# Reading the softplus sum of a selective scan from PSUM, with two rings of two in place of four slots

## What was changed

The product `dx` and, in the front of window 1 (the second warm-up window), the running sum `ss` read the softplus sum from its PSUM bank, with `no_log` (a column of zero) as the scalar. The bank is freed by `dx` instead of by `D`. In the front of window 1 the copy `D` is gone. From the front of window 2 on, dt lives in slots 0 and 1 of `dt`, the product in slots 2 and 3, each reused two tiles later, with waits on the stores that read them. The slots of the tables move: `dx` comes up to six steps earlier, `sm1` to `sm3` two later.

```diff
@@ -107,10 +107,10 @@
     tiles = [(i, b + 6 * i) for i in range(NT)]
     return (((at, "xp"), *[(s - (1 if i else 0), f"dt{i}") for i, s in tiles], *[(s + 6, f"sm{i}") for i, s in tiles]),
             ((b, "XP"), *[(s + 4 + k // 2, f"{x}{i}") for i, s in tiles for k, x in enumerate("ARE")],
-             *[(s + 6, f"L{i}") for i, s in tiles], *[(s + 13, f"D{i}") for i, s in tiles]),
+             *[(s + 6, f"L{i}") for i, s in tiles], *(() if warm else [(s + 12, f"D{i}") for i, s in tiles])),
             (*[(s + 4, f"d{i}") for i, s in tiles],
-             *([(s + 11, f"ss{i}") for i, s in tiles] if warm else ()),
-             *[(s + (12 if warm else 17), f"dx{i}") for i, s in tiles]))
+             *([(s + 8, f"ss{i}") for i, s in tiles] if warm else ()),
+             *[(s + (9 if warm else 11), f"dx{i}") for i, s in tiles]))
 
 
 
@@ -142,21 +142,21 @@
 POOL_2 = table(*CONV_2[2])
 
 
-PE_SOFT = ((25, "dt0"), (29, "dt1"), (30, "sm0"), (33, "dt2"), (34, "sm1"), (37, "dt3"), (38, "sm2"), (42, "sm3"),
+PE_SOFT = ((25, "dt0"), (29, "dt1"), (30, "sm0"), (33, "dt2"), (36, "sm1"), (37, "dt3"), (40, "sm2"), (44, "sm3"),
            (45, "z0"), (48, "z1"), (50, "z2"), (53, "z3"))
 ACT_SOFT = (*[(31 + 4 * i, f"A{i}") for i in range(NT)], *[(31 + 4 * i, f"R{i}") for i in range(NT)],
             *[(32 + 4 * i, f"E{i}") for i in range(NT)], *[(33 + 4 * i, f"L{i}") for i in range(NT)],
-            *[(38 + 4 * i, f"D{i}") for i in range(NT)], (51, "Z0"), (54, "Z1"), (57, "Z2"), (59, "Z3"), (61, "SZ"))
+            *[(37 + 4 * i, f"D{i}") for i in range(NT)], (51, "Z0"), (54, "Z1"), (57, "Z2"), (59, "Z3"), (61, "SZ"))
 PE_3 = table(*CONV_3[0], (18, "xp"), *PE_SOFT)
 ACT_3 = table(*[x for x in CONV_3[1] if x[1] != "SX"], (SILUS, "SX"), (23, "XP"), *ACT_SOFT)
 POOL_3 = table(*CONV_3[2])
 PE_FULL = table((-5, "x0"), (-2, "c0"), (2, "x1"), (4, "c1"), (6, "x2"), (9, "c2"), (12, "x3"), (15, "c3"), (22, "xp"), *PE_SOFT)
 ACT_FULL = table((1, "X0"), (5, "V0"), (7, "X1"), (10, "V1"), (12, "X2"), (16, "V2"), (18, "X3"), (22, "V3"), (22, "SX"),
                  (29, "XP"), *ACT_SOFT)
-DVE_FULL = table(*[(31 + 4 * i, f"d{i}") for i in range(NT)], *[(40 + 4 * i, f"dx{i}") for i in range(NT)])
+DVE_FULL = table(*[(31 + 4 * i, f"d{i}") for i in range(NT)], *[(36 + 4 * i, f"dx{i}") for i in range(NT)])
 POOL_FULL = table((3, "hs0"), (3, "hl2"), (7, "hs1"), (7, "hl3"), (11, "hs2"), (15, "hs3"), (19, "hl0"), (23, "hl1"))
 POOL_LAST = only(POOL_FULL, lambda name: name not in ("hl0", "hl1"))
-EMPTIED_BY = {"x": "X", "c": "V", "z": "Z", "d": "R", "s": "D", "k": "K"}
+EMPTIED_BY = {"x": "X", "c": "V", "z": "Z", "d": "R", "k": "K"}
 
 
 PROJ_PE, PROJ_ACT = {7: 0, 11: 1, 14: 2, 17: 3}, {13: 0, 17: 1, 20: 2, 22: 3}
@@ -430,6 +430,12 @@
         def soft_d(f, i):
             return zs[:, 0, i, :] if f.at == 0 else h[:, JUNK + 3, :] if f.at <= WARM else zs[:, f.buf, 3, :]
 
+        def dt_slot(f, i):
+            return dt[:, i if f.at < WARM else i % 2, :]
+
+        def dtx_slot(f, i):
+            return dt[:, i if f.at < WARM else 2 + i % 2, :]
+
         def front_bank(w, name):
 
             kind, i = name[0], int(name[-1]) if name[-1].isdigit() else 0
@@ -523,11 +529,11 @@
                     sp.dma_start(a["to_end_d"][f.buf, i], to_end[:, i, :]).then_inc(s_kept_dt[i], 16)
                 else:
                     sp.wait_ge(s_act, FRONT.act_at(f, f"D{i}"))
-                    sp.dma_start(a["dt_d"][f.buf, i], dt[:, i, :]).then_inc(s_kept_dt[i], 16)
+                    sp.dma_start(a["dt_d"][f.buf, i], dt_slot(f, i)).then_inc(s_kept_dt[i], 16)
 
             def keep_dtx(f, i):
                 sp.wait_ge(s_dve, FRONT.dve_at(f, f"dx{i}"))
-                sp.dma_start(a["dtx_d"][f.buf, i], dt[:, i, :]).then_inc(s_kept[i], 16)
+                sp.dma_start(a["dtx_d"][f.buf, i], dtx_slot(f, i)).then_inc(s_kept[i], 16)
 
             def load_spread(f, i):
 
@@ -624,14 +630,12 @@
                         load_b(n)
                     load_spread(w, 3)
                     if n:
-                        keep_dt(n, 0)
-                        keep_dt(n, 1)
-                        keep_dtx(n, 0)
+                        keep_both(n, 0)
+                        keep_both(n, 1)
+                        keep_dtx(n, 2)
                         keep_dt(n, 2)
-                        keep_dtx(n, 1)
                         load_spread(n, 0)
                         keep_dt(n, 3)
-                        keep_dtx(n, 2)
                         load_front(n)
                         keep_dtx(n, 3)
                 if n and not n.warm:
@@ -707,12 +711,18 @@
                         op = nc.scalar.activation(soft_e(f, i), ps, ACT.Abs)
                     elif kind == "R":
 
-                        if f.at:
-                            act.wait_ge(s_kept[i], 16 * f.at)
-                        op = nc.scalar.activation(dt[:, i, :], ps, ACT.Relu)
+                        if f.at == 1:
+                            act.wait_ge(s_kept[i], 16)
+                        elif f.at == WARM:
+                            act.wait_ge(s_kept[i % 2], 16 * WARM)
+                        elif i < 2:
+                            act.wait_ge(s_kept_dt[i + 2], 16 * f.at)
+                        if f.at >= WARM and i >= 2:
+                            act.wait_ge(s_kept_dt[i - 2], 16 * (f.at + 1))
+                        op = nc.scalar.activation(dt_slot(f, i), ps, ACT.Relu)
                     elif kind == "D":
 
-                        op = nc.scalar.activation(dt[:, i, :], ps, ACT.Identity, bias=no_log[:, 0:1])
+                        op = nc.scalar.activation(dt_slot(f, i), ps, ACT.Identity, bias=no_log[:, 0:1])
                     elif kind == "X":
 
                         if i >= 2:
@@ -797,7 +807,9 @@
                     if x is units[1] and e == 0:
 
                         act.wait_ge(s_crow, 16 * len(WINDOWS))
-                        act.wait_ge(s_kept[NT - 1], 16 * len(WINDOWS))
+                        for i in range(NT):
+                            act.wait_ge(s_kept_dt[i], 16 * len(WINDOWS))
+                            act.wait_ge(s_kept[i], 16 * len(WINDOWS))
 
                     ps = x.up[e // 2 % len(x.up)]
                     op = nc.scalar.activation(x.hid[:, e, :], ps[:, (e % 2) * UNIT:(e % 2 + 1) * UNIT],
@@ -1022,19 +1034,32 @@
 
                     if f.at == 0:
                         dve.wait_ge(s_dve, FRONT.dve_at(f, f"t{i}"))
+                        each, more = dt[:, i, ::-1], zero
+                    else:
+                        dve.wait_ge(s_pe, FRONT.pe_at(f, f"sm{i}"))
+                        dve.wait_ge(s_kept_dt[i], 16 * f.at)
+                        each, more = front_bank(f, f"sm{i}")[:, ::-1], no_log
+                    op = nc.vector.tensor_tensor_scan(to_end[:, i, 0:T][:, ::-1],
+                                                      each, more[:, 0:1].broadcast_to([P, T]), 0.0,
+                                                      ALU.add, ALU.add)
+                elif f.at == 0:
+
+                    dve.wait_ge(s_dve, FRONT.dve_at(f, f"ss{i}"))
+                    op = nc.vector.tensor_tensor(dt[:, i, :], xc[:, f.buf, i, :], dt[:, i, :], ALU.mult)
+                else:
+
+                    if f.warm:
+                        dve.wait_ge(s_pe, FRONT.pe_at(f, f"sm{i}"))
                     else:
                         dve.wait_ge(s_act, FRONT.act_at(f, f"D{i}"))
-                        dve.wait_ge(s_kept_dt[i], 16 * f.at)
-                    op = nc.vector.tensor_tensor_scan(to_end[:, i, 0:T][:, ::-1],
-                                                      dt[:, i, ::-1], zero[:, 0:1].broadcast_to([P, T]), 0.0,
-                                                      ALU.add, ALU.add)
-                else:
-
-                    if f.warm:
-                        dve.wait_ge(s_dve, FRONT.dve_at(f, f"ss{i}"))
-                    else:
-                        dve.wait_ge(s_kept_dt[i], 16 * (f.at + 1))
-                    op = nc.vector.tensor_tensor(dt[:, i, :], xc[:, f.buf, i, :], dt[:, i, :], ALU.mult)
+                    if f.at == WARM and i < 2:
+                        dve.wait_ge(s_kept[i + 2], 16 * WARM)
+                    elif f.at > WARM and i < 2:
+                        dve.wait_ge(s_kept[i + 2], 16 * f.at)
+                    elif f.at >= WARM:
+                        dve.wait_ge(s_kept[i - 2], 16 * (f.at + 1))
+                    op = nc.vector.scalar_tensor_tensor(dtx_slot(f, i), front_bank(f, f"sm{i}")[:, :], no_log[:, 0:1],
+                                                        xc[:, f.buf, i, :], ALU.add, ALU.mult)
                 op.then_inc(s_dve, 1)
 
             def gate(w, i):
@@ -1285,6 +1310,8 @@
                     of, was = users[-1]
                     if of.at == 0 and was[:2] == "dt":
                         pe.wait_ge(s_dve, FRONT.dve_at(of, f"t{was[2]}"))
+                    elif was[0] == "s":
```

(3 more changed lines are left out.)

## What the kernel has to compute

```python
xc = silu(conv(xi) + conv_b)
dt = softplus(x_dbl[..., :16] @ dt_W.T + dt_b)
for t in range(L):
    h = exp(dt[t] * A) * h + (dt[t] * xc[t]) * B[t]     # 512 channels x 16 states
    y[t] = sum_n(h * C[t])
```

## Baseline

| | |
|---|---|
| time, median of 3 runs | 836.76 us (834.73 to 839.29) |
| span of the profiled execution, slowest core | 831.3 us |
| VectorE busy over the span | 688.6 us (83%) |
| GpSimd busy | 558.3 us (67%) |
| TensorE busy | 602.5 us (72%) |
| ScalarE busy | 481.6 us (58%) |
| 370 to 500 us (in the scanning windows): VectorE / GpSimd busy | 119.0 / 115.3 of 130 us |
| 75 to 245 us (warm-up): VectorE / ScalarE / GpSimd busy | 145.1 / 123.1 / 118.5 of 170 us |
| `dx`, line 1037 | 24 times, 53.0 us; shortest 0.68, median 2.88, longest 3.28 us |
| `ss`, line 1028, in the window from 75 us | 4 times, 6.96 us; shortest of all 1.21, longest 3.32 us |
| `d`, line 1005, in the scanning windows | 12 times, median 0.417, longest 1.183 us |

### One profiled run, no edit

One profiled execution on the slowest core, in us unless ns is written; L12 is line 12 of the kernel. 1 busy time (PEld: TensorE's weight loads), 2 busy tenths in 40 slices (PEclk: granted clock), 3 DMA queues, 4 the chain that ended last, 5 costly groups with the idle time before them and its releaser, 6 DMA issues. The chain is left out here.

```text
span 831.3 us, 6730 instructions; the slowest of 8 cores (824.1 to 831.3 us)
## 1 busy us (share of the span) xinstructions
PE 602.5 (72%) x1796; PEld 264.9 (32%) x1796; DVE 688.6 (83%) x965; ACT 481.6 (58%) x849; POOL 558.3 (67%) x220
## 2 busy tenths in 40 slices
PE   6897888995936685688766598676356458696994
PEld 2242333432301221133221133121023234263884
DVE  1478986788898899898999898999899998895446
ACT  3359758885775654766664667664553346630353
POOL 0038658666699977899977799977896547781000
PEclk9798999996967688798789699698568588586998
DMA  4249649334503316222414122414232002000000
GB/s 121 94 152 270 207 146 304 136 144 183 215 0 127 142 44 213 97 114 102 158 49 165 49 114 101 155 52 153 86 115 101 0 1 101 0 1 1 13 14 25
DMA packets 23132, 88.67 MB, mean 107 GB/s; under 512 B 3291, under 2 KB 4837, under 8 KB 15542
## 3 DMA queue, kind: packets, MB, share of 16 engines
q1 hardware_dynamic: 23094, 88.24, 30.5%
HBM read 74.20 MB, written 14.03 MB: 106 GB/s over the span
## 5 line engine op out<-in xcount | busy, mean ns | idle before, releaser
L930 POOL TENSOR_TENSOR p<-h,c_rows 128x2048 f32<-128x2048 f32 x63 | 285.6, 4534 | 93.4 <-DVE h L1212 91.6
L917 POOL TENSOR_TENSOR u_pool<-dtx_s,b_rows 128x1024 f32<-128x1024 f32 (+1 forms) x96 | 266.5, 2779 | 49.1 <-DVE h L1200 45.3
L1212 DVE TENSOR_TENSOR_SCAN h<-da_vec,state,u_vec 128x512 f32<-128x512 f32 x128 | 163.8, 1280 | 13.2 <-ACT da_vec L839 0.9
L839 ACT ACTIVATE da_pool<-dt_s,a_neg 128x512 f32<-128x512 f32 x224 | 151.1, 685 | 24.6 <-DVE h L1200 23.5
L1212 DVE TENSOR_TENSOR_SCAN h<-da_pool,state,u_pool 128x512 f32<-128x512 f32 x128 | 156.9, 1261 | 5.8 <-ACT da_pool L839 5.8
L839 ACT ACTIVATE da_vec<-dt_s,a_neg 128x512 f32<-128x512 f32 x160 | 113.8, 716 | 17.9 <-DVE h L1212 17.4
L1182 DVE TENSOR_TENSOR u_vec<-b_ps,dtx_s 128x512 f32<-128x512 f32 x144 | 99.2, 689 | 21.4 <-ACT b_ps L755 13.4
L1487 PE MATMUL y<-p,fold 128*32 128x512 f32 x504 | 78.3, 700 | 37.4 <-POOL p L930 37.4
L1354 PE MATMUL fb<-x_t,fw 128*128 128x512 f32 x128 | 67.2, 650 | 12.0 <-DMA fw<-in_fw 7.3
L1200 DVE SCALAR_TENSOR_TENSOR h<-da_pool,u_pool 128x512 f32<-128x512 f32 x96 | 61.9, 684 | 13.3 <-ACT da_pool L839 9.6
L743 ACT COPY state<-h 128x4 f32<-128x4 f32 x62 | 12.1, 195 | 97.8 <-DVE h L1212 97.7
(11 more groups left out here) (293 smaller groups left out, 937.2 us busy)
## 6 DMA issues: line engine op xcount, KB each, us to landing
dtx_s<-dtx_d SPq DMA_DIRECT2D x24, 1024.0 KB, 8.4
dt_s<-dt_d SPq DMA_DIRECT2D x16, 1024.0 KB, 5.5
dt_s<-to_end_d SPq DMA_DIRECT2D x8, 1026.0 KB, 8.1
b_rows<-bc SPq DMA_DIRECT2D x6, 1024.0 KB, 5.7
dtx_d<-dt_and_rows SPq DMA_DIRECT2D x24, 256.0 KB, 2.9
dt_d<-dt_and_rows SPq DMA_DIRECT2D x16, 256.0 KB, 2.2
c_rows<-bc SPq DMA_DIRECT2D x16, 256.0 KB, 4.0
x_t<-in_x_t SPq DMA_DIRECT2D x6, 512.0 KB, 4.7
```

The lines of the kernel that those rows point to most:

```text
L839: nc.scalar.activation(out, src, ACT.Exp, scale=a_neg[:, w.dir, s:s + 1]).then_inc(s_exp, 1)
L917: nc.gpsimd.tensor_tensor(u_pool[:, at:at + many, :], dtx_s[:, i % 2, 4 - many:4, :], b_rows[:, w.buf, q:q + 1, :].broadcast_to([P, many, ...
L930: nc.gpsimd.tensor_tensor(p[:, to:to + 4, :], h[:, at:at + 4, :], c_rows[:, q:q + 1, :].broadcast_to([P, 4, T]), ALU.mult).then_inc(s_mul, 1)
L1212: nc.vector.tensor_tensor_scan(h[:, s % RING, :], da, u, state[:, w.dir, s:s + 1], ALU.mult, ALU.add).then_inc(s_scan, 1)
```

## Timing with the edit

New time over old: 1.009, so slower.

The kernel after took 844.0 us (median of 4 runs, 842.41 to 869.91), the kernel before 838.0 us in the same comparison (834.73 to 862.21); the ratio is 1.009 (95% interval 1.0051 to 1.0129). The change made the kernel 0.9% slower. The profiled execution of after has a span of 840.6 us on its slowest core, against 831.3 us.

A forecast was written before the change was run, and what follows sets the result against it. VectorE was taken to bound the four scanning windows, over 90% busy, with GpSimd waiting on its scans. The sum was 836.8 - 26 (scanning windows) - 5 (warm-up) + 2 (waits) = 808 us, 8 times in 10 between 797 and 822.

The forecast's parts named there:

- The product drops from 2.2 us to about 0.7: VectorE's product of xc and dt, reading the sum from PSUM, takes about 0.7 us each instead of 2.2 us.
- Each product inside a scanning window gives 2.2 us: Four scanning windows: 2.2 us less for each of 12 products, 26 us, nearly all on the path.
- Against it, 2 us: Loss of 2 us: softplus sums await the product, ScalarE awaits dt stores, e+1-1 may meet a busier GpSimd.
- The warm-up windows give 5 us: Two warm-up windows: cheaper products and running sums save 9 us, 5 counted because VectorE idles behind ScalarE.
- The strongest way to be slower: Rings delay ScalarE's Relu and the product, exponentials late, 2.5 us for each of 20 tiles: 845 us; chance of slower 0.04.

## Review

### Why the prediction was wrong

The prediction was 808 us (797 to 822), 3.4% faster; the kernel took 844.0 us and became 0.9% slower (ratio 1.009, 1.0051 to 1.0129).

**The main cause, shown:** the product of xc and dt now reads the PSUM bank of the softplus sum, and so holds it. There is one bank for these sums, and the next tile's sum (5.4 to 6.5 us of TensorE) can't start until the product is done, while the terms e+1-1 and ln(1+e) of the tile after wait for that sum, since their slots are read by it. This was shown with two variants of the kernel after in which the product reads dt from SBUF again. They differ in one wait: whether ScalarE's copy frees the bank, as before the change, or VectorE's product. The first took 832.95 us, the second 859.11: 26.2 us, about the size of the whole gain that was forecast. (The kernel before took 833.55 us in that series. The product had both inputs in SBUF and took 2.4 and 1.45 us in the mean, so its hold is somewhat longer than that of the kernel after.) With the terms of odd tiles in two more slots, so that they no longer wait for that sum, and the product still reading PSUM, the kernel took 824.55 us, 0.9845 of the kernel before.

TensorE's clock fell along with it. In the three windows measured the sum of the second tile took 3.70 us at a granted clock of 1.00 before the change and 5.46 us at 0.68 in the mean after it. The one moved wait alone turned 3.70 us into 6.04. So the held bank makes the sums start late and run longer; what each of the two costs was not isolated.

Point by point:

- *The product drops from 2.2 us to about 0.7.* Right: 0.73 us each, VectorE busy 23.5 us less over the span. The Trainium skill, page "SBUF — State Buffer", section "Who interferes with whom", says that a VectorE instruction with two SBUF inputs contends with a GpSimd instruction that reads SBUF, while one with at most one SBUF input, outside the two-port modes, does not. The trace agrees: 2.88 us in the median with both inputs in SBUF, 0.73 with one in PSUM.
- *Each product inside a scanning window gives 2.2 us, as a group with one lasted 9.47 us and one without it 6.79.* The size was right where the product does not stand ahead of a sum that is needed soon: a scanning window has 16 groups of four steps, numbered 0 to 15, and group 12, which holds the last product after the change and held one before, fell from 9.5 to 6.9 us. Group 13 fell from 10.1 to 7.0, but for another reason: its product moved to an earlier group, and with dear products in the new slots it took 7.0 us as well. Groups 8 to 11 rose by 0.9, 3.7, 2.2 and 1.1 us. Two group lengths of a kernel say what an instruction costs there, and not what happens when its release order changes.
- *Against it, 2 us for sums that wait for the product instead of the copy, and for an e+1-1 that may meet a busier GpSimd.* **This is the step that failed.** Both effects were named and put at 2 us together, with no row behind the figure; they took more than the cheaper products and the earlier slots gave. The clock of the sums was no term at all. e+1-1 ran in a gap: in the kernel before it started 0.17 us ahead of GpSimd's 4.6 us product and took 0.40 us. In the kernel after it comes 0.6 to 2.3 us late, falls behind that product and takes 2.5 to 4.3 us in the third and fourth tile of each window; the 12 of the three windows rose from 6.9 to 25.0 us. With an instruction of the same form in its place that reads PSUM (the term is then left out), the late instruction took 0.69 us, and the kernel was 1% faster than after the change. The page of the Trainium skill named above counts `tensor_scalar` among the operations that can take the pair of SBUF ports that VectorE shares with GpSimd, and says that issue order decides who blocks; the two traces agree, 0.40 us just ahead of GpSimd and 4.26 us just behind it.
- *The warm-up windows give 5 us.* They gave none: 84.0 and 81.6 us for 80.3 and 82.5, 2.8 us more together. The running sum now reads the bank of the softplus sum too and takes 1.22 us each, but VectorE idles 7.1 us before the four of them, waiting for TensorE. ScalarE's relu, which waited for no store before, waits 1.1 to 5.0 us a core for stores in the second of these windows. Which part of the loss is the bank, which the stores and which the new slots was not isolated.
- *The strongest way to be slower: the rings of two, by their waits on stores and on ScalarE's copy, 845 us.* The time came close to it, the reason is another: with rings, slots and store waits kept and the bank freed by the copy, the kernel took 832.95 us, not above the kernel before (833.55). The figure of 845 does not follow from its own terms either: 2.5 us for each of 20 tiles are 50 us.

### What to carry to other kernels

An operand moved from SBUF to PSUM lengthens the life of a bank, so before the saving is counted, follow who waits for that bank next and how far ahead of need it is now; with a single bank, the copy that looks redundant is what lets the next tile start. The engine that is kept waiting can lose twice: here TensorE's sums started late and then ran at a lower granted clock as well. In a kernel in which VectorE and GpSimd are both busy about 90% of a stretch, a short SBUF instruction may be cheap only because it starts in GpSimd's gap: look at its shortest and longest time, and at what it waits for, before anything ahead of it is moved. Second slots for half of the terms behind the bank gave back about 2.4% here, with the single bank kept (0.9845 of the kernel before in place of 1.009).

### What the runs showed of the hardware

The same `tensor_scalar` of 128x512, SBUF to SBUF, took 0.40 us when it started 0.17 us ahead of GpSimd's product, and 4.26 us when it started 0.55 us behind it; it ended 0.29 us after GpSimd's. The cost also moves between instructions: in the two variants that differ only in who frees the bank, the late term stood behind GpSimd in the second, and the same product of dt and xc, with two SBUF inputs, fell from 2.4 to 1.45 us in the mean. Taking one such wait away can thus make another appear, and the sum of busy times (23.5 us less after the change, in a slower kernel) doesn't tell which way the time goes.

The same eight matmuls of a softplus sum took 3.70 us where the granted clock was 1.00, 5.40 us where it was 0.68 and 6.50 us where it was 0.56. Before the change half of these sums ran at 1.00, and with the bank held by the product none did.
